# A chain of transformer layers: half of the batches' attention and routing moved in among the steps of the first mixture of experts

### What does this kernel compute?

```python
# layer 0, attention: 16 heads of 8; y is a context of 4 batches of keys (64 each)
q = softmax(heads(ln(x) @ Wq.T + bq), axis=-1)     # over the 8 of a head
k = softmax(heads(y @ Wk.T + bk), axis=-1); v = heads(y @ Wv.T + bv)
D_inv = 1 / sum(q * sum(k))
out = q + (q @ (k^T v)) * D_inv
x = x + tanh(g) * (out @ Wp.T + bp)
# layer 0, feed-forward: 64 experts with a width of 64, 6 a token, and a shared one of 256
scores = sigmoid(ln(x) @ router.T)
top = top_k(scores + bias, 6); probs = scores[top] / sum(scores[top])
# an expert takes its first CAP tokens; a token's position is counted over the tokens ahead of it
h = gelu(x @ w1[e]); out = sum_e probs[e] * (h @ w2[e])
x = x + tanh(g) * (out + gelu(x @ sw1.T) @ sw2.T)
```

### What does the change do?

Half 0 goes through attention, layer norm and router ahead of the experts; batches 2 and 3 only to their queries. The steps run in the order half 0, half 1, with the shared blocks first in each. At set steps of half 0 stand, for batches 2 and 3: transposes of the queries (5), attention (7), transposes (10), projection (12, 13), residual (13, 14), layer norm and transposes (16, 19), router (21), choice (22 to 28), positions (28) and gates (31). On ACT all casts of weights end before the first Gelu; on POOL 27 of the 68 blocks of low weights are made ahead of the steps and 41 among steps 2 to 22. Keys, values and key blocks of layer 1, and the values of layer 2, move among the steps of half 1, the key blocks from POOL to DVE. The diff, cut to its core (bank numbers, signals and helpers that only rename are left out):

```diff
-        OPEN1 = 2 * SHARED1
...
+        QT1, KVO1, OT1, OP1 = 5, 7, 10, 12
+        RES1, NORM1, TURN1, LOGITS1, CHOOSE1 = 13, 16, 19, 21, 22
+        POS1 = 28
+        KT1, V1, SIM1 = STEPS1 + 1, [STEPS1 + 3, STEPS1 + 5], STEPS1 + 9
+        KBLK1 = [STEPS1 + k for k in (4, 12, 18, 22)]
+        ONES1 = [STEPS1 + k for k in (13, 17, 19, 21)]
+        HIGH1 = [(0, 0), (0, 1), (1, 0), (1, 1), (0, 2), (1, 2), (0, 3), (1, 3)]
+        LOW1 = [(0, 0, 9), (0, 9, 18), (1, 0, 9), (1, 9, 18), (0, 18, 22), (0, 22, 27), (1, 18, 22), (1, 22, 27),
+                (0, 27, 31), (0, 31, 34), (1, 27, 31), (1, 31, 34)]
+        EARLY1 = 3
+        LOWAT1 = {2: 3, 4: 4, 6: 5, 8: 6, 10: 7, 12: 8, 15: 9, 17: 10, 22: 11}
+        NEED1 = {0: 3, 9: 4, 18: 8, 27: 12}
         LAG1 = 3
...
+            def low_weights(n):
+                j, a, z = LOW1[n]
...
+                tt(low[pk][:, a], ctx_in[pk][:, a], hi[:, a].bitcast(F32), ALU.subtract).then_inc(sig["w_lo"], 1)
+            def low_states(b):
                 pool.wait_ge(sig["hT"], B + b + 1)
                 a = slice(b * T, (b + 1) * T)
                 tt(hTlo[:, a], hT[:, a], hThi[:, a].bitcast(F32), ALU.subtract).then_inc(sig["hT_lo"], 1)
-            key_blocks(2)
+            rsqrt(0)
+            for n in range(EARLY1):
+                low_weights(n)
+            rsqrt(1, [0, 1])
+            low_states(0)
+            low_states(1)
             for i in range(2 * STEPS1):
                 pool.wait_ge(sig["h_hi"], i + 1)
...
-                mid = H1 if i < OPEN1 else Hg
+                mid = H1 if shared1(i) else Hg
                 tt(Hlo[i % 3], mid[:, i % 2, :], Hhi[i % 3].bitcast(F32), ALU.subtract).then_inc(sig["h_lo"], 1)
+                if i in LOWAT1:
+                    low_weights(LOWAT1[i])
+                if i in (RES1, RES1 + 1):
+                    rsqrt(1, [2 + i - RES1])
+                if i in (TURN1, TURN1 + 1):
+                    low_states(2 + i - TURN1)
...
+            def attend0(b):
+                pe.wait_ge(sig["q0T_set"], b + 1)
+                pe.wait_ge(sig["kvb_set"], B)
+                pe.wait_ge(sig["q0_sub"], 2) if b < 2 else pe.wait_ge(sig["o_tok"], 2)
+                if b == 2:
+                    pe.wait_ge(sig["resid"], 2)
+                for j in range(2):
+                    m = mm(bank(KVO0[b])[:, j * (C + H):(j + 1) * (C + H)],
+                           qT[:, (2 * b + j) * P:(2 * b + j + 1) * P], kvb[:, b, :], start=True, stop=True)
+                m.then_inc(sig["kvo_mm"], 1)
...
+            def project0(b):
+                pe.wait_ge(sig["oT_set"], b + 1)
+                k, at = OUT0[b]
+                for j in range(2):
+                    o = bank(k)[:, at + j * C:at + (j + 1) * C]
+                    mm(o, ones[:], row0[:, 3, :], start=True, stop=False)
+                    mm(o, qT[:, (2 * b + j) * P:(2 * b + j + 1) * P], w("wp0"), start=False, stop=False)
+                    m = mm(o, oT[:, (2 * b + j) * P:(2 * b + j + 1) * P], w("wp0"), start=False, stop=True)
+                m.then_inc(sig["out_ready"], 1)
             def attn0():
+                for b in (0, 1):
+                    ln_T(0, b)
+                    queries0(b)
+                values_kv0()
+                pe.wait_ge(load["attn"], 16)
+                for b in (0, 1):
+                    queries0_transpose(b, 6 + b, 0)
+                for b in (0, 1):
+                    attend0(b)
+                for b in (2, 3):
+                    ln_T(0, b)
+                for b in (0, 1):
+                    attended0_transpose(b, b, 0)
+                for b in (0, 1):
+                    project0(b)
+                for b in (2, 3):
+                    queries0(b)
+                for b in (0, 1):
+                    ln_T(1, b)
+                router1(0)
+            def keys24():
+                for k, s in enumerate((2, 4)):
+                    m = mm(bank(1)[:, k * 256:(k + 1) * 256], w(f"wk{s}"), w("ctxT"), start=True, stop=True)
+                m.then_inc(sig["kT_mm"], 1)
...
                 for i in range(2 * STEPS1 + LAG1):
                     if i < 2 * STEPS1:
-                        hf, m = step1(i)
+                        hf, m = divmod(i, STEPS1)
                         t = slice(hf * HALF, (hf + 1) * HALF)
-                        if i == 0:
...
+                        if hf == 0 and m in NEED1:
+                            pe.wait_ge(sig["w_lo"], NEED1[m])
                         if m == 0:
                             pe.wait_ge(sig["hT_lo"], 2 * hf + 2)
-                        if m == SHARED1:
-                            pe.wait_ge(sig["gT_set"], hf + 1)
+                        if i == QT1:
+                            pe.wait_ge(sig["gT_set"], 1)
+                            queries0_transpose(2, 0, 0)
+                            queries0_transpose(3, 0, 256)
+                        if i == KVO1:
+                            attend0(2)
+                            attend0(3)
+                        if i == OT1:
+                            attended0_transpose(2, 0, 0)
+                            attended0_transpose(3, 0, 256)
+                        if i in (OP1, OP1 + 1):
+                            project0(2 + i - OP1)
+                        if i == TURN1:
+                            ln_T(1, 2)
+                            ln_T(1, 3)
+                        if i == LOGITS1:
+                            router1(1)
                         if i == POS1:
                             positions1(1)
...
+                        if i == POS1 + 3:
                             gates_transpose(1)
...
+                        if i == KT1:
                             pe.wait_ge(sig["gT_set"], 2)
...
-                        if i == SIM1 + 3:
+                            keys24()
+                        if i in V1:
+                            values24(2 + 2 * V1.index(i))
...
                         three(bank(6 + i % 2), w1, m, hThi[:, t], hTlo[:, t], True, True).then_inc(sig["mA"], 1)
-                        if i >= OPEN1:
-                            if i >= OPEN1 + 2:
-                                pe.wait_ge(sig["hg"], i - OPEN1 - 1)
+                        if i == SHARED1:
+                            positions1(0)
+                            gates_transpose(0)
+                            pe.wait_ge(sig["spread_set"], len(CUT1) - 1)
+                        if m == SHARED1:
+                            pe.wait_ge(sig["gT_set"], hf + 1)
+                        if not shared1(i):
+                            if gated1(i) > 2:
+                                pe.wait_ge(sig["hg"], gated1(i - 2))
                             g = m - SHARED1
                             mm(bank(4 + i % 2), spread64[:, g * P:(g + 1) * P], gT[:, t], start=True, stop=True)\
                                 .then_inc(sig["mG"], 1)
                     if i >= LAG1:
                         v = i - LAG1
-                        hf, m = step1(v)
+                        hf, m = divmod(v, STEPS1)
                         pe.wait_ge(sig["h_lo"], v + 1)
                         three(bank(2 + hf), w2, m, Hhi[v % 3], Hlo[v % 3], m == 0, m == STEPS1 - 1)\
                             .then_inc(sig["hg_used"], 1)
...
+            ln_out(0, 0)
+            ln_out(0, 1)
+            exp_queries0(0)
+            high_weights(0)
+            exp_queries0(1)
+            high_weights(1)
+            spread(0)
+            queries0_out(0)
+            queries0_out(1)
+            high_weights(2)
+            ln_out(0, 2)
+            ln_out(0, 3)
+            attended0_out(0)
+            attended0_out(1)
+            high_weights(3)
+            for k in (1, 2, 3):
+                spread(k)
+            ln_out(1, 0)
+            ln_out(1, 1)
+            exp_queries0(2)
+            exp_router1(0)
+            exp_queries0(3)
...
+            for n in range(4, len(HIGH1)):
+                high_weights(n)
             for i in range(2 * STEPS1 + 1):
                 if i < 2 * STEPS1:
                     act.wait_ge(sig["mA"], i + 1)
...
+                    if i >= 2:
+                        act.wait_ge(sig["h_lo"], i - 1) if shared1(i - 2) else act.wait_ge(sig["hg"], gated1(i - 2))
                     A(H1[:, i % 2, :], PS[:, 6 + i % 2, :], ACT.Gelu_apprx_tanh).then_inc(sig["h1"], 1)
                 if i >= 1:
...
+                if i == QT1:
+                    act.wait_ge(sig["q0T_mm"], B)
+                    copy(qT[:, HALF:2 * HALF], PS[:, 0, :]).then_inc(sig["q0T_set"], 2)
+                if i == OT1:
+                    act.wait_ge(sig["oT_mm"], B)
+                    copy(oT[:, HALF:2 * HALF], PS[:, 0, :]).then_inc(sig["oT_set"], 2)
+                if i == TURN1:
+                    act.wait_ge(sig["ln_T"], 2 * B)
+                    copy(hThi[:, HALF:2 * HALF], PS[:, 3, :])
+                    copy(hT[:, HALF:2 * HALF], PS[:, 3, :]).then_inc(sig["hT"], 2)
+                if i == LOGITS1:
```

(152 more changed lines are left out.)

240 lines of the change are left out of this document (60 added, 180 removed).

### What did one profiled run look like?

How to read it: one execution, slowest core, us unless ns; L and a number is a source line. 1 busy time by engine, 2 the same in 40 slices (tenths; PEclk the granted TensorE clock), 3 DMA queues, 4 the chain that set the end, 5 groups by cost and what they waited for, 6 DMA issues and landing times.

```text
span 530.8 us, 7001 instructions
## 1 busy us (share of the span) xinstructions
PE 453.6 (85%) x2368; PEld 357.6 (67%) x2368; DVE 324.0 (61%) x825; ACT 242.2 (46%) x507; POOL 241.2 (45%) x196
## 2 busy tenths in 40 slices
PE   2776699999999879952998988879998989779887
PEld 1665568888778557741786767757785679646686
DVE  5677776554664287867343749776774700589963
ACT  1464555667666547510334341115543358335351
POOL 2396756778787533220677458134430000225330
PEclk9678699999999999965799998889996899989999
DMA  8500000000000190000000000020000000000001
GB/s 360 217 1 0 0 2 1 2 0 2 0 2 0 37 427 16 0 2 0 0 2 0 1 1 0 1 109 1 1 0 2 0 1 1 0 1 0 2 0 41
DMA packets 2195, 16.39 MB, mean 31 GB/s; under 512 B 368, under 2 KB 1008, under 8 KB 1264
## 3 DMA queue, kind: packets, MB, share of 16 engines
q1 hardware_dynamic: 2160, 15.94, 7.5%
HBM read 15.42 MB, written 0.52 MB: 30 GB/s over the span
## 4 chain that ended last, share of the span: by engine, by line
PE 44%; DVE 22%; POOL 19%; issue 10%; ACT 3%; DMA 1%; POOLq 0%; DVEq 0%; ACTq 0%
POOL rounded_scores L409 11%; POOL rounded_probsT L409 6%; PE banks L729 5%; PE banks L766 3%; PE banks L854 3%; PE banks L855 3%; PE banks L856 3%; DVE ln_h L1412 3%; PE banks L736 3%; DVE smax L1633 2%; DVE ln_stats L1396 2%; PE banks L912 2%; PE banks L955 2%; PE banks L963 2%; DVE in_first L1430 2%
## 5 line engine op out<-in xcount | busy, mean ns | idle before, releaser
L362 POOL TENSOR_TENSOR ln_rstd<-ln_var_eps,half_neg 128x2 f32<-128x2 f32 x32 | 22.6, 708 | 137.6 <-DVE ln_var_eps L1401 137.4
L1583 DVE TENSOR_TENSOR scores<-region,banks 128x512 f32<-128x512 f32 x64 | 43.8, 687 | 48.5 <-POOL rounded_scores L409 23.5
L409 POOL TENSOR_TENSOR rounded_scores<-scores,rounded_probsT 128x512 fp32r<-128x512 f32 x43 | 56.0, 1305 | 17.4 <-ACT rounded_probsT L1279 17.4
L1272 ACT ACTIVATE region<-banks 128x512 f32<-128x512 f32 x68 | 40.7, 598 | 37.7 <-PE banks L660 33.1
L1206 ACT ACTIVATE scores<-scores 128x512 f32<-128x512 f32 x48 | 30.3, 631 | 56.7 <-DVE scores L1634 33.9
L736 PEld LDWEIGHTS banks<-in_first,scores 128*128 128x128 f32 x192 | 23.4, 143 | 34.0 <-issue 14.2
L1279 ACT CAST rounded_probsT<-scores 128x512 fp32r<-128x512 f32 x64 | 39.3, 613 | 7.2 <-DVE scores L1583 6.6
L1430 DVE SCALAR_TENSOR_TENSOR in_first<-banks,tanh_gain,in_first 128x256 f32<-128x256 f32 x32 | 15.2, 475 | 41.2 <-PE banks L983 30.7
L1300 ACT CAST rounded_probsT<-scores 128x512 fp32r<-128x512 f32 x32 | 19.8, 620 | 43.1 <-PE banks L856 26.2
L736 PE MATMUL banks<-in_first,scores 128*128 128x128 f32 x192 | 29.8, 278 | 9.9 <-ACT scores L1206 5.5
L1735 DVE TENSOR_TENSOR scores<-banks,hT 128x512 f32<-128x512 f32 x32 | 21.7, 689 | 23.7 <-POOL rounded_scores L428 12.4
(11 more groups left out here) (291 smaller groups left out, 1225.7 us busy)
## 6 DMA issues: line engine op xcount, KB each, us to landing
in_moe0a<-p_moe0a SPq DMA_DIRECT2D x1, 2176.0 KB, 11.9
in_moe0b<-p_moe0b SPq DMA_DIRECT2D x1, 2176.0 KB, 16.7
w_high<-p_mixw SPq DMA_DIRECT2D x1, 2080.0 KB, 8.0
in_moe0a<-p_moe2a SPq DMA_DIRECT2D x1, 2048.0 KB, 13.1
in_moe0b<-p_moe2b SPq DMA_DIRECT2D x1, 2048.0 KB, 17.5
w_high<-p_gqa SPq DMA_DIRECT2D x1, 1408.0 KB, 5.7
in_first<-p_first SPq DMA_DIRECT2D x1, 1228.0 KB, 5.2
in_attn<-p_attn SPq DMA_DIRECT2D x1, 993.0 KB, 7.2
```

The lines of the kernel that those rows point to most:

```text
L409: tt(Hlo[i % 3], mid[:, i % 2, :], Hhi[i % 3].bitcast(F32), ALU.subtract).then_inc(sig["h_lo"], 1)
L1272: A(H1[:, i % 2, :], PS[:, 6 + i % 2, :], ACT.Gelu_apprx_tanh).then_inc(sig["h1"], 1)
L1583: tt(Hg[:, i % 2, :], H1[:, i % 2, :], PS[:, 4 + i % 2, :], ALU.mult).then_inc(sig["hg"], 1)
```

### What were the times without the change?

| | before |
|---|---|
| time, median of 3 | 537.41 us (535.21 to 539.75) |
| profiled execution | 532.61 us, its span 530.8 us |
| PE busy | 453.6 us (85%) |
| DVE busy | 324.0 us (61%) |
| ACT busy | 242.2 us (46%) |
| POOL busy | 241.2 us (45%) |

### Faster or slower?

About level: a run takes 0.42% more time than it did.

The changed kernel takes 540.29 us (median of 20; 537.24 to 546.60), the one before 537.58 us (median of 20 as well). The ratio is 1.0042, with a 95% interval of 1.0027 to 1.0057: 2.3 us slower (1.5 to 3.1), where 4 to 5 us faster was forecast. The ratio counts only executions in the faster of the chip's two states; four of the profiled executions further down are of the slower one, and what they take longer lies behind the experts. The profiled execution of the changed kernel took 538.79 us, its span 537.0 us.

What follows compares the result with a forecast made beforehand. TensorE was taken as the bound once the gates are stored, 1.62 us per step. A gain of 15 us less 11 given back summed to -4 to -5: 532.5 us predicted, range 525 to 541.

Steps and rivals of the forecast that it cites:

- The lead: Ahead of the experts: with half the attention taken off, gates stored near 50.5 us, 16.5 us earlier; gain 15 us.
- the choice itself: From the start of the choice of experts to the stored gates: 14.3 us before, taken as 12.5 us.
- two shared steps not yet computed: When the gates arrive, two shared steps less are done, costing 6 more matmuls, 1.4 us.
- What was given back: Among the experts' steps: costs of the work moved in on TensorE, POOL, DVE and the clock, 11 us.
- POOL's backlog: Steps of half 0: 15 us of moved-in work against 6 us of room puts POOL behind by about 9 us.
- Small matmuls: TensorE among the steps: about 45 moved in at 0.11 us, 5 us; POOL's delay hides 4, leaving 1.
- strongest way to slower: Delays of POOL, TensorE and DVE add (9 + 5 + 4), gates' wait shrinks by only 12: about 543 us.
- The clock: TensorE's clock falling while it waits for the gates, together with key blocks on DVE: 1 us.

### Why was the prediction wrong?

**The lead came out as forecast, by luck in its parts.** The forecast had the choice of experts start near 38 us and the gates of the first half stored near 50.5; they came at 36.61 and 50.31, a lead of 16.7 us. But the queries began 6.0 us earlier (13.34 instead of 19.34), which the forecast did not have, and from there to the choice it took 23.3 us where the forecast had 18.7; the choice itself took 13.7 us, forecast 12.5. Less 1.4 us for two shared steps not yet computed, 15.3 us were to be had (forecast 15). The sum failed on the other side.

**What was given back was put at 11 us and was 17.4** (the stretch from the first gate product to the last w2 product became 18.85 us longer, less the same 1.4). The main cause of the slower time is this: the moved attention, norm, router and keys are not free fill between the steps. In that stretch PE had been busy for 114.8 of 116.2 us, and PE, ACT, DVE and POOL hand one another data every 1.62 us, so that work put in between delays the chain. PE was busy for 12.7 us more and idle for 6.2 us more, and the experts ended 2.2 us later, where the timed kernel is 2.3 us slower. 13.0 us of the longer stretch lie in the gated steps of half 0. Runs that took single parts out account for about 8 us of it: 5.4 for the low weights and the attention together, 2.1 for table loads, 0.5 for the clock. The terms:

- *The step that failed: that POOL's backlog is what is given back, 9 us, and that TensorE's small matmuls disappear in it.* With all late low weights made ahead of the gated steps instead, the steps from the first gated one on took 1.8 us less, not 9; and 2.0 us were lost ahead of them, as the gates came later beside a busy POOL, so that the experts' whole stretch took 0.15 us more. With 2.5 us of small matmuls taken out alone, the gated steps took the same 129.26 us. With both edits they took 3.5 us less. So the low weights do hide these matmuls, as forecast, but they cost 1.8 us, and 3.5 where the matmuls are fewer, and not 9: once they are gone, the steps wait for something else.
- *Small matmuls, forecast 45 at 0.11 us, 5 us in all, 4 of them hidden behind POOL.* There were 64. Of PE's 12.7 us, 1.4 are six large matmuls and about 2 the half clock; the other 9.3 make an estimated 0.145 us for each small one. This term was missized twice, in number and in price.
- *The sum came near the forecast's strongest way to slower, and this is luck.* That way added the delays of POOL, TensorE and DVE (9, 5 and 4, 18 us in all) to a lead of only 12 and gave 543 us. 17.4 us were given back, but not by these terms: POOL's was 1.8 to 3.5, and POOL's and TensorE's did not add.
- *The attention's own price.* With only stubs of it among the steps (four small matmuls on PE, ACT's two copies; residual, norms and router stay), and the low weights out of the way, the steps ended 3.6 us earlier than with the low weights out of the way alone.
- *Two table loads, not in the forecast at all.* The Exp of the second half's router scores now stands among the Gelus; ACT loads tables twice for it, 1.28 us each. With a Gelu in its place the experts ended 2.07 us earlier. Before, both halves' Exp ran ahead of the first Gelu. The Trainium skill (ScalarE: Activation LUTs, What ACT_TABLE_LOAD costs) gives about 1,283 ns for a load and about 2.66 us with the drain for each switch of sets; the trace agrees on the load (1.28 us), but both switches with the Exp between them took 2.99 us here (92.38 to 95.37 us) and not twice 2.66, and 2.07 us is what this chain lost by them.
- *The clock, forecast with the key blocks at 1 us.* PE waited for the gates with a granted clock of 0.54, mostly at the lower of its two levels (1.2 and 2.4 GHz), and the first eight large matmuls behind the gates took 0.43 us each instead of 0.23. Kept busy by 31 matmuls that nobody reads, it stayed at 1.00, and the experts ended 2.8 us earlier; 2.2 of these are a larger lead, and only some 0.5 lie among the steps. Before, the four shared steps filled this wait, and the first gated steps ran at 0.23. The Trainium skill (TensorE: Matmul & The Clock Gate, Part 1) says that the gate's default is the lower level and that activity lifts it; both traces agree (0.54 while it waited, 1.00 kept busy).
- *The opening of half 1, also not in the forecast.* In a shared step ACT may begin the next Gelu but one only after POOL's subtraction. The four shared steps used to run ahead of the gates, where this cost nothing; two of them now stand in the middle, together with the keys and values. The subtractions of steps 33 to 36 are 2.26, 2.57 and 2.56 us apart instead of 1.62, 2.5 us in all. ACT's timeline of the changed kernel has the wait:

```profile
125.09 0.60 ACT L1331 ACTIVATE region<-banks 128x512 f32<-128x512 f32 x1 [0.97 <-POOL rounded_scores L423]
...
127.66 0.60 ACT L1331 ACTIVATE region<-banks 128x512 f32<-128x512 f32 x1 [1.46 <-POOL rounded_scores L423]
```

This last term is read from the trace alone; no run isolated it. The terms overlap and are not a full account. No run took apart what is left of the 17.4 us, so its cause stays open; the trace shows long gaps there at the positions of half 1 (5.2 us between two subtractions) and at a key block and a layer norm on DVE (4.1 us by ACT's rows, steps 46 and 47).

### What carries over to other kernels?

A loop whose engines pass data on at every step has little room, even if each engine but one shows idle time: count the busy time and the hand-overs that an insertion adds on every engine, step by step. An engine's backlog is no price by itself: here 13 us of POOL's work among the steps were worth 1.8 us. And an experiment that takes one engine's work away can show nothing because another's stands behind it; take both away as well. Look for two hidden prices of an insertion: a function of another table set, and a wait that leaves TensorE idle just ahead of the work it is to speed up. Work that covered a wait (here four shared steps) is no longer free when the wait is moved away from it.

### What did the runs show of the hardware that was not expected?

Some operations of DVE on SBUF last about until POOL's operation beside them ends, however small they are: those with two inputs in SBUF and the TENSOR_SCALAR ones. In the changed kernel two `kv_blocks` operations of 16 columns took 2.04 and 2.45 us while POOL subtracted low weights (15.84 to 21.02 us), and 0.22 us once it was idle; this lies ahead of the gates, so some 4 us of the lead may have gone there (read from the trace, not tried). In the kernel before, with POOL idle, they took 0.23 us. The two of a layer norm took 2.29 us beside POOL against 0.60 without. With the low weights moved into the wait for the gates, an addition and a multiplication of 256 columns took 2.54 and 1.50 us instead of 0.43 and 0.42, and the gates came later.

```profile
16.45 2.04 DVE L1536 TENSOR_SCALAR kv_blocks<-in_first,banks 128x16 f32<-128x16 f32 x1
...
18.61 2.45 DVE L1536 TENSOR_SCALAR kv_blocks<-in_first,banks 128x16 f32<-128x16 f32 x1
...
21.18 0.22 DVE L1536 TENSOR_SCALAR kv_blocks<-in_first,banks 128x16 f32<-128x16 f32 x1
```

Operations with a tensor in PSUM, such as the product of the gates (0.69 us), kept their time beside POOL, and so did the small MATCH_REPLACE8 of the choice (0.21 us). The Trainium skill (GPSIMD Engine Reference, 1. Specifications) says that GpSimd's SBUF interfaces are shared with VectorE, with contention for instructions in a 2-port mode or with two SBUF inputs. The traces agree in kind: the ones of 2.54 and 1.50 us have two SBUF inputs. For the TENSOR_SCALAR ones they do not show which mode these ran in.
